# Preparing the second feed-forward part's rows during attention

### What is the reference?

```python
def fp4_linear(x, w):          # fp4_quant_dequant: blocks of 16, scale = max|x| / 6,
    xq = fp4_quant_dequant(x)  # each value rounded to the grid 0, .5, 1, 1.5, 2, 3, 4, 6
    wq = fp4_quant_dequant(w)
    return jnp.einsum('bsk,nk->bsn', xq, wq)

def ffn(x):
    h = silu(fp4_linear(x, w_gate)) * fp4_linear(x, w_up)
    return fp4_linear(h, w_down)

x = L0_attn_x
x = x + 0.5 * ffn(layernorm(x))
x = x + causal_softmax_attention(layernorm(x))   # q, k, v = x @ W_q, x @ W_k, x @ W_v
x = x + 0.5 * ffn(layernorm(x))
```

### What does the change do?

The preparation of the second feed-forward part's rows becomes part of the attention steps: attention step k also takes statistics of sequence k-1, the deviation and normalisation of k-2, maxima and quotient of k-3, and rounding and rescale of k-4. The result goes to `late_xq`, which has room for all sequences; attention steps 9 to 11, which hold only such work, lie among feed-forward steps 0 to 2. VectorE adds the mixed rows to `resid` straight from PSUM (`mixed` is gone), and ScalarE takes two of the four probability copies. Normalisation for the feed-forward is always ScalarE's, `xn` has two buffers, and the middle steps of attention and of the second feed-forward part are unrolled instead of looped.

```diff
-        xn = sb("xn", [P, T, D])
+        xn = sb("xn", [P, 2, T, D])
+        late_xq = sb("late_xq", [P, B * T, D])
-        mixed = sb("mixed", [P, T, P])
...
 # schedule
-            loop(eng, attend, 2, B - 3, 2)
-            last_rows(0, "statistics")
-            attend(B - 2, B - 2, (0,))
-            last_rows(0, "normalise")
-            attend(B - 2, B - 2, (1,))
-            last_rows(0, "scales")
-            last_rows(1, "statistics")
...
+            steps(attend, 2, B - 3)
+            attend(B - 2, B - 2, (0, 1, 2, 3))
+            attend(B - 1, B - 1, (0, 1, 2))
             last_rows(0, "transpose")
             attend(B - 1, B - 1, (3,))
+            attend(B, B, (0, 1))
             weights("table for feed-forward")
             attend(B, B, (2,))
             last(0, 0, False, (0,))
             attend(B, B, (3,))
-            loop(eng, last, 2, B - 3, 2)
-            steps(last, B - 2, B + 1)
+            for k in range(3):
+                attend(B + 1 + k, B + 1 + k, (0,))
+                last(k, k, False, (1,))
+                attend(B + 1 + k, B + 1 + k, (1, 2))
+                last(k, k, False, (2,))
+                attend(B + 1 + k, B + 1 + k, (3,))
+                last(k + 1, k + 1, False, (0,))
+            last(3, 3, False, (1, 2))
+            steps(late, 4, B + 1)
 # GpSimd, attention step
+                if seq(k - 2) and 0 in parts:
+                    inv_std(ffn_norm, B + b - 2, False)
+                if seq(k - 4) and 1 in parts:
+                    x_add_magic(B + b - 4)
-                if seq(k + 2) and 3 in parts:
+                if seq(k + 2) and 2 in parts:
                     if k >= -1:
                         pool.wait_ge(s_anT, b + 2)
-                    normalise(att_norm, b + 2, b + 2, b + 2)
-                if seq(k - 1) and 3 in parts:
-                    pool.wait_ge(s_mixed, b)
-                    g.tensor_tensor(tiles(b - 1), tiles(b - 1), mixed[:, :, :], ALU.add).then_inc(s_att, 1)
+                    an_normalise(b + 2)
+                if seq(k - 3) and 3 in parts:
+                    pool.wait_ge(s_xsum, B + b - 3)
+                    x_quotient(B + b - 3, (k - 3) % 2)
+                if seq(k - 4) and 3 in parts:
+                    x_rescale(B + b - 4, late_xq[:, bass.ds((b - 4) * T, T), :])
 # ScalarE, attention step
-                        for t in range(T):
-                            last = s.activation(mixed[:, t, :], b_g[:, par, t * P:(t + 1) * P], ACT.Copy,
-                                                scale=rinv[:, par, t:t + 1])
-                        last.then_inc(s_mixed, 1)
+                    if i in (2, 3) and seq(k):
+                        probs_copy(n - 1, i - 1, k == 0 and i == 2)
+                    if i == 0 and seq(k - 4):
+                        x_scales(B + b - 4)
+                        x_square(B + b - 4)
+                        x_round_number(B + b - 4)
+                    if i == 1 and seq(k - 2):
+                        act.wait_ge(s_xv, B + b - 3)
+                        x_normalise(B + b - 2, b - 2, k % 2, (0, 1))
+                    if i == 2 and seq(k - 2):
+                        x_normalise(B + b - 2, b - 2, k % 2, (2, 3))
 # VectorE
+            def add_mixed(b, par):
+                dve.wait_ge(s_o, 4 * b + 4)
+                dve.wait_ge(s_rinv, b + 1)
+                for t in range(T):
+                    row = resid[:, bass.ds(b * T + t, 1), :].rearrange("p t d -> p (t d)")
+                    last = v.scalar_tensor_tensor(row, b_g[:, par, t * P:(t + 1) * P], rinv[:, par, t:t + 1], row,
+                                                  ALU.mult, ALU.add)
+                last.then_inc(s_att, 1)
...
+                    if i == 0 and seq(k - 2):
+                        mean_variance(ffn_norm)
                     if i == 0 and seq(k - 1):
                         probs_copy(n - 1, 3, False)
-                    elif i > 0 and seq(k):
-                        probs_copy(n - 1, i - 1, k == 0 and i <= 2)
+                    elif i == 1 and seq(k):
+                        probs_copy(n - 1, 0, k == 0)
...
+                    if i == 1 and seq(k - 3):
+                        x_largest(B + b - 3, (k - 3) % 2)
+                        x_down(B + b - 3)
+                        x_inverse(B + b - 3)
+                    if i == 2 and seq(k - 1):
+                        add_mixed(b - 1, (k - 1) % 2)
+                    if i == 2 and seq(k - 4):
+                        x_take_magic(B + b - 4)
+                    if i == 3 and seq(k - 1):
+                        moments(ffn_norm, B + b - 1, b - 1, True)
 # TensorE
-                        pe.wait_ge(s_mixed, B - 1 + t)
+                        pe.wait_ge(s_att, B - 1 + t)
```

More of the change, by code:

```diff
@@ L254, in run_layers, with late @@
             first_rows(0, "statistics")
+            def late(b, k):
+                last(b, k, False)
             weights("quantise", 0)
@@ L319, in run_layers @@
             attend(0, 0, (1, 2, 3))
-            attend(1, 1, (0,))
-            weights("table for attention")
-            attend(1, 1, (1, 2))
+            attend(1, 1, (0, 1, 2))
             first(B + 1, B + 1, True, (2,))
             attend(1, 1, (3,))
-            loop(eng, attend, 2, B - 3, 2)
-            last_rows(0, "statistics")
-            attend(B - 2, B - 2, (0,))
-            last_rows(0, "normalise")
-            attend(B - 2, B - 2, (1,))
-            last_rows(0, "scales")
-            last_rows(1, "statistics")
[L333 to L339, removed]
+            steps(attend, 2, B - 3)
+            attend(B - 2, B - 2, (0, 1, 2, 3))
+            attend(B - 1, B - 1, (0, 1, 2))
             last_rows(0, "transpose")
             attend(B - 1, B - 1, (3,))
[L342 to L347, removed]
+            attend(B, B, (0, 1))
             weights("table for feed-forward")
-            last_rows(2, "scales")
-            last_rows(3, "statistics")
             attend(B, B, (2,))
             last(0, 0, False, (0,))
[L353 to L357, removed]
-            attend(B, B, (3,))
-            last_rows(2, "grid")
-            last(1, 1, False, (2,))
-            loop(eng, last, 2, B - 3, 2)
-            steps(last, B - 2, B + 1)
+            attend(B, B, (3,))
+            for k in range(3):
[7 more added lines that the diff above has]
+            steps(late, 4, B + 1)
         def seq(k):
@@ L446, in inv_std, with an_normalise, x_quotient @@
                                 ALU.mult).then_inc(norm.s_rstd, 1)
[L448 to L457, removed]
+            def an_normalise(b):
+                pool.wait_ge(att_norm.s_rstd, 2 * b + 2)
+                g.tensor_tensor(an_scaled[:, :, :], tiles(b), att_norm.rstd[:, :].unsqueeze(2).to_broadcast([P, T, D]),
+                                ALU.mult).then_inc(s_anscaled, 1)
+                pool.wait_ge(s_anscaled, b + 1)
+                g.tensor_tensor(an[:, :, :], an_scaled[:, :, :],
+                                att_norm.nmean_rstd[:, :].unsqueeze(2).to_broadcast([P, T, D]),
+                                ALU.add).then_inc(att_norm.s_rows, 1)
+            def x_quotient(n, par):
                 pool.wait_ge(s_xinv, n + 1)
                 g.tensor_tensor(x_v4[:, :].rearrange("p (n k) -> p n k", k=BLOCK),
-                                xn[:, :, :].rearrange("p t (n k) -> p (t n) k", k=BLOCK),
+                                xn[:, par, :, :].rearrange("p t (n k) -> p (t n) k", k=BLOCK),
                                 x_inv[:, 0:T * NB].unsqueeze(2).to_broadcast([P, T * NB, BLOCK]),
@@ L578, in w_copy, with x_normalise @@
                                  ACT.Copy, scale=0.5).then_inc(s_wcopy, 1)
-            def normalise(norm, n, b):
-                act.wait_ge(s_xv, n)
-                act.wait_ge(norm.s_rstd, 2 * n + 2)
-                for t in range(T):
-                    last = s.activation(norm.rows[:, t, :], resid[:, bass.ds(b * T + t, 1), :], ACT.Identity,
-                                        bias=norm.nmean_rstd[:, t:t + 1], scale=norm.rstd[:, t:t + 1])
-                last.then_inc(norm.s_rows, 1)
+            def x_normalise(n, b, par, some=range(T)):
+                act.wait_ge(ffn_norm.s_rstd, 2 * n + 2)
+                for t in some:
+                    last = s.activation(xn[:, par, t, :], resid[:, bass.ds(b * T + t, 1), :], ACT.Identity,
+                                        bias=ffn_norm.nmean_rstd[:, t:t + 1], scale=ffn_norm.rstd[:, t:t + 1])
+                if some[-1] == T - 1:
+                    last.then_inc(ffn_norm.s_rows, 1)
             def x_scales(n):
@@ L685, in weights @@
             def weights(piece, m=0):
-                if piece == "table for attention":
+                if piece == "table for feed-forward":
                     act.wait_ge(s_table, 1)
-                    load_table(ACT.Exp)
-                elif piece == "table for feed-forward":
-                    act.wait_ge(s_table, 2)
```

(56 more changed lines are left out.)

95 lines of the change are left out of this document (48 added, 47 removed).

### What did one profiled run look like?

The page is one execution under the profiler, slowest core; times in us unless marked ns, Lnnn a source line. Parts: engine busy times, 40 slices in busy tenths (PEclk is TensorE's granted clock), DMA queues, the critical chain, the costliest instruction groups (busy, mean ns, idle before and its releaser), DMA issues. The chain is left out here.

```text
span 291.2 us, 5659 instructions
## 1 busy us (share of the span) xinstructions
PE 243.4 (84%) x1487; PEld 188.2 (65%) x1487; DVE 218.3 (75%) x539; ACT 187.4 (64%) x427; POOL 226.8 (78%) x293
## 2 busy tenths in 40 slices
PE   0037798989998899999999995976799899989995
PEld 0024466676866769877877774753467668668784
DVE  1886999989889956445656556659999898888680
ACT  2446677787788565756666656375677877885562
POOL 5677799989989986646555597598989899898461
PEclk9999999999999999999999999899999999999999
DMA  6800000000000000000000000000001011011012
GB/s 157 233 0 0 2 1 2 0 1 0 0 0 2 1 0 2 0 2 2 2 1 0 0 0 0 3 0 0 0 3 38 0 36 36 0 38 36 3 40 68
DMA packets 7389, 5.19 MB, mean 18 GB/s; under 512 B 263, under 2 KB 6599, under 8 KB 7367
## 3 DMA queue, kind: packets, MB, share of 16 engines
q1 hardware_dynamic: 7366, 4.93, 6.1%
HBM read 2.83 MB, written 2.10 MB: 17 GB/s over the span
## 5 line engine op out<-in xcount | busy, mean ns | idle before, releaser
L1043 PE MATMUL b_g<-wguT,xqT 128*128 128x352 f32 x128 | 46.3, 484 | 10.4 <-ACT hqT L639 7.2
L1080 PE MATMUL b_d<-wdT,hqT 128*128 128x128 f32 (+1 forms) x384 | 54.0, 276 | 0.3 <-ACT hqT L639 0.2
L492 POOL TENSOR_TENSOR hq<-h_ngrid,h_nscale 128x352 f32<-128x352 f32 x64 | 50.9, 815 | 2.8 <-DVE h_ngrid L878 2.7
L481 POOL TENSOR_TENSOR h_v<-hid,h_inv 128x704 f32<-128x704 f32 x32 | 44.4, 1388 | 9.8 <-DVE h_inv L861 9.6
L1080 PEld LDWEIGHTS b_d<-wdT,hqT 128*128 128x128 f32 (+1 forms) x384 | 47.9, 191 | 1.2 <-ACT hqT L639 1.0
L1051 PE MATMUL b_u<-wguT,xqT 128*128 128x352 f32 x128 | 44.4, 470 | 2.1 <-DVE hid L839 2.1
L839 DVE TENSOR_TENSOR hid<-sg,b_u 128x704 f32<-128x704 f32 x32 | 27.8, 870 | 13.7 <-PE b_u L1051 13.6
L1043 PEld LDWEIGHTS b_g<-wguT,xqT 128*128 128x128 f32 x128 | 22.3, 193 | 22.8 <-ACT hqT L639 10.0
L937 DVE COPY probsT<-b_u 128x128 f32<-128x128 f32 (+3 forms) x32 | 15.6, 488 | 24.9 <-PE b_u L1127 24.9
L1051 PEld LDWEIGHTS b_u<-wguT,xqT 128*128 128x128 f32 x128 | 23.6, 194 | 15.3 <-DVE hid L839 4.3
L621 ACT ACTIVATE sg<-b_g 128x704 f32<-128x704 f32 x32 | 24.1, 755 | 14.1 <-PE b_g L1043 14.0
(11 more groups left out here) (102 smaller groups left out, 508.2 us busy)
## 6 DMA issues: line engine op xcount, KB each, us to landing
out<-resid SPq DMA_DIRECT2D x8, 256.0 KB, 2.3
resid<-L_attn_x SPq DMA_DIRECT2D x2, 256.0 KB, 4.6
w_gate_raw<-L_ffn_w_gate SPq DMA_DIRECT2D x1, 176.0 KB
w_up_raw<-L_ffn_w_up SPq DMA_DIRECT2D x1, 176.0 KB
w_down_raw<-L_ffn_w_down SPq DMA_DIRECT2D x1, 176.0 KB, 6.4
qkv_raw<-L_attn_W_q SPq DMA_DIRECT2D x1, 64.0 KB, 8.6
qkv_raw<-L_attn_W_k SPq DMA_DIRECT2D x1, 64.0 KB, 2.5
qkv_raw<-L_attn_W_v SPq DMA_DIRECT2D x1, 64.0 KB, 3.7
```

Of the source, the lines that this page charges most:

```text
L481: g.tensor_tensor(h_v4[:, j, :].rearrange("p (n k) -> p n k", k=BLOCK), hid[:, j, :, :].rearrange("p t (n k) -> p (t n) k", k=BLOCK), h_in ...
L492: g.tensor_tensor(hq[:, j, t, 0:F].rearrange("p (n k) -> p n k", k=BLOCK), h_ngrid[:, j, t * F:(t + 1) * F].rearrange("p (n k) -> p n k", ...
L1043: last = t_.matmul(b_g[:, t, 0:F], xqT[:, par, c * P:(c + 1) * P], wguT[:, 0, :], start=True, stop=True)
L1080: last = t_.matmul(at, hqT[0:r, t, c * P:(c + 1) * P], wdT[0:r, c, :], start=False, stop=(c == FC - 1))
```

### How fast was the old version?

| | |
|---|---|
| time, median of 3 runs | 292.03 us (291.69 to 292.13) |
| profiled execution | 292.96 us, span 291.2 us |
| granted TensorE clock, mean | 0.992 |
| TensorE matmul busy | 243.4 us (84%) |
| VectorE busy | 218.3 us (75%) |
| ScalarE busy | 187.4 us (64%) |
| GpSimd busy | 226.8 us (78%) |
| GpSimd on the chain that ended last | 15% of the span |
| TensorE on that chain | 9% of the span |

### What did the forecast say?

Bounds: the matmul queue in attention, GpSimd's quotient, sum and rescale chain in the second feed-forward part. Terms -3.5 - 1.5 + 4 - 2 = -3 us, less about 1 us for waits, gave 290.0 us, range 284.5 to 296.0.

### Did it help?

Change in run time: +0.96%.

The changed kernel took 294.88 us (median of 4 runs, 293.33 to 295.90) against 291.97 us (4 runs) for the kernel before: ratio 1.0096, interval 1.0051 to 1.0142. It is slower by about 1%.

What follows compares the result with a forecast made beforehand.

Steps and rivals of the forecast that it cites:

- The start of the part may give 1 to 2 us more.: Start of the second feed-forward part: GpSimd's residual add and rescale, queued before the first down products, may give 1 to 2 us.
- Where the preparation is gone, TensorE alone sets the step; four or five steps, 3 to 4 us.: Second feed-forward part: without row preparation GpSimd has slack; TensorE's idle, about 0.75 us a step, gives 3 to 4 us.
- Attention pays 3 to 4.5 us, 1 to 1.5 us in each of three steps: Attention steps 3 to 5, carrying both norms: GpSimd, VectorE and ScalarE pass or touch 8.2 us, costing 3 to 4.5 us.
- The old loss at the end of attention, 2 to 3 us, mostly goes.: Last attention steps: TensorE time lost to three preparations there before the change, some 2 to 3 us, mostly goes.
- About 1 us for waits between four nearly full queues.: Waits between the four nearly full in-order engine queues: about 1 us taken off the summed gain.

### Why was the prediction wrong?

The forecast was 290.0 us (284.5 to 296.0), a gain of 2 us; measured was 294.88 us against 291.97, a loss of 2.9 us. The range held the time, the direction was wrong.

**The main cause.** The change puts what is left of the preparation of sequences 5 to 7 in blocks between the parts of the first three feed-forward steps. Each engine works through its queue in order, so such a block makes feed-forward work that is ready wait behind a row operation that is not. From the first gate product of sequence 0 to that of sequence 4 ("gate 0 to gate 4" below) the changed kernel took 47.4 us, the kernel before 42.2 us. With this row work left out (so that sequences 5 to 7 use sequence 4's rows) it took 37.1 us, and the whole kernel 283.92 us. With the same row operations over the same three steps, but woven in one by one as in the first feed-forward part, it took 41.0 us and the whole kernel 287.88 us: 7.0 us less than the changed kernel by the medians, 6.0 us by the ratios to the kernel before (1.0096 and 0.9891), and 1.1% less than that kernel. So the place of the operations, with the clock's fall behind its waits, costs 6 to 7 us of kernel time and turns a gain into a loss. The Trainium skill says the same of the queues, in "Perfetto Trace Analysis", per-engine timelines: ScalarE, VectorE and GpSimd are strict first-in first-out. The trace agrees: the copy that TensorE waited 4.16 us for had its data at 196.6 us and began at 200.16 us, behind a scale that waited 2.58 us and 1.63 us of normalisation for sequence 7.

**What failed in the prediction, step by step:**

- *"The start of the part may give 1 to 2 us more."* This step failed. I took GpSimd's residual add out of its queue and did not read what the new schedule puts in its place. Gate 0 to gate 4, the first four steps, took 5.1 us more. With the add's gain and the loss mixed, no run gives the add's part alone.
- *Where the preparation is gone, TensorE alone sets the step; four or five steps, 3 to 4 us.* The mechanism was right: GpSimd's busy share at 240 to 250 us fell from 9.23 to 5.22 of 10 us and the step from about 11.4 to 10.58 us. The number of steps was too high. Only the steps behind the first gate product of sequence 4 are free of row work, and from there to the end it became 2.0 us shorter.
- *Attention pays 3 to 4.5 us, 1 to 1.5 us in each of three steps, because all three engines pass or touch a step's length.* The sum was right, 3.3 us; its make-up was not, so part of that was luck. Four steps take 8.59 to 8.65 us instead of 7.97, 0.6 to 0.7 us more each, and the last piece 0.8 us more. No engine went beyond a step: by their busiest windows (160 to 180 us) GpSimd did some 8.1 us of work in a step of 8.59 (9.38 of 10), VectorE 7.7 (8.96) and ScalarE 7.4 (8.60), where I had 8.5, 8.8 and 8. With ScalarE's normalisation moved to the end of the step the first of the longer steps went back to 7.97 us, and the later ones rose to 9.19. So the first was a matter of place; for the others a chain through GpSimd is the likely cause, which no run shows alone.
- *The old loss at the end of attention, 2 to 3 us, mostly goes.* Right in kind, too small: from the last value products to gate 0 the time fell from 17.4 to 12.3 us, 5.1 us. A fall of the clock to 0.50 from 181 to 184 us, which the kernel before had behind a wait of 2.70 us, went with it.
- *About 1 us for waits between four nearly full queues.* This was the mis-sized term: the same rows placed singly instead of in blocks gave 6 to 7 us. I had reckoned waiting as a small surcharge on busy time. In the stretch where it was lost no engine was full: from 210 to 220 us GpSimd was busy 8.48 of 10 us, VectorE 6.31, ScalarE 5.69 and TensorE 5.85. A sum of busy times cannot see this; who stands behind whom can.
- *Not in the prediction at all:* GpSimd's normalisation for attention was moved one piece ahead, which puts 2.1 us of it in front of a row sum at the end of the first feed-forward part. The stretch from the start of the first feed-forward part to that of attention became 0.9 us longer, and about as much or more in all traces of kernels with this order (99.0 to 100.6 us against 98.1). No run took this alone.

**Rivals.** That the amount of row work was too much for these steps is refuted by the woven kernel. That feed-forward blocks ought simply to come first is refuted too: with each feed-forward piece ahead of its block of row work the stretch took 47.3 us and the kernel 295.39 us, since VectorE then waited 8.3 us for row sums ahead of work that TensorE needed. Spread over six steps the same blocks still cost 8.0 of 10.2 us (kernel 292.04 us), and in one run ahead of the feed-forward work they gave 302.87 us. That attention alone carries the loss is refuted by the traces: its steps lost 3.3 us, its end gave 5.1 back.

**The clock.** In the changed kernel TensorE idled 4.16 us, and its granted clock was 0.50, 1.2 GHz, from 200 to 206 us; four gate matmuls took 2.72 instead of 1.35 us. With the gap filled by 32 unused transposes the clock stayed at 1.00 there, and the kernel took 292.62 us, 1.7 us less by the ratios and 2.3 by the medians, though the clock then fell behind a later gap of 2.25 us (0.66 on the mean from 210 to 215 us). The Trainium skill ("TensorE: Matmul & The Clock Gate", part 1) calls the lower level the default and says that activity releases it; the trace agrees in that the level fell in the idle time and came back under load. The clock's fall follows the waits and is by this run up to some 2 us of the loss, with the reserve that from the gate products of sequence 1, whose clock was kept, to those of sequence 2 it still took 11.95 us (11.88 without the transposes). It is not apart from the main cause: in the traced run of the woven kernel it did not fall.

**Open.** The woven kernel changes the places on three engines at once; which engine's order matters most was not tried. The 3.9 us that the row work still costs there were not taken apart. The change also unrolls loops; no run keeps them, though with the row work left out each later step took 10.58 us in unrolled form.

### What carries over to other kernels?

When work is moved into the steps of a software pipeline, adding up each engine's busy time says only whether it can fit. For each engine, write down what stands directly ahead of the operations that the bottleneck waits for, and whether it will be ready: a block whose own operations wait for each other across engines belongs in single operations between those of the steps, in places where the answer has come. Here the sign was that with the same operations all engines did less in the same time: in 20 us from 190 on, TensorE was busy 15.0 us in blocks and 16.1 woven in, VectorE 15.7 and 18.6, ScalarE 12.2 and 14.3, GpSimd 13.2 and 16.7. That spoke for order and against capacity.

### What did the hardware show besides?

VectorE's row difference and GpSimd's quotient, the same two operations, meet twice in the changed kernel:

```profile
177.11 0.69 DVE L858 TENSOR_TENSOR x_ngrid<-x_magic,x_sum 128x512 f32<-128x512 f32 x1
177.15 1.56 POOL L441 TENSOR_TENSOR x_v<-xn,x_inv 128x512 f32<-128x512 f32 x1
...
190.91 1.06 POOL L441 TENSOR_TENSOR x_v<-xn,x_inv 128x512 f32<-128x512 f32 x1
191.22 1.29 DVE L858 TENSOR_TENSOR x_ngrid<-x_magic,x_sum 128x512 f32<-128x512 f32 x1
```

Without the other the difference takes 0.69 us (at 196.72 us) and the quotient 1.06. Where VectorE began first, it took its 0.69 us and GpSimd 0.5 us more; where GpSimd began first, it took its 1.06 us and VectorE 0.6 us more. In the kernel before it is the same: at 95.73 us, beside GpSimd's rescale of hidden rows begun just before it, the difference took 1.23 us, and at 180.10 us, beside GpSimd's residual add, it took 0.68 us and the add 1.80 instead of 1.27. Beside GpSimd's power operation on a 128x4 tile the difference took 0.68 us. So in these meetings the one that begins second is held up, by about the time that they overlap, up to 0.6 us each. That is a cost of packing more rows' work onto both, and no sum of single durations contains it.
